# V is split one head ahead and loaded two heads ahead in a recurrent and attention kernel

## The edit

In GpSimd's stream the split of head d+1 now comes right after normalised p of head d, ahead of the group's other work; before, it waited for p of head d+2. SyncE issues the V load of head d+2 behind the transposes of head d; before, that of head d+1. In steps 1 and 2 the store of the last V rows comes behind the load. The low half of p stays on VectorE.

```diff
--- before.py
+++ after.py
@@ -384,16 +384,15 @@
                 sp.wait_ge(v_out[n % 2][0], 16 * (NBL // 2))
             load_values(0)
             load_values(1)
-            turn(0)
-            for d in range(1, HEADS):
+            for d in range(HEADS):
                 turn(d)
-                if d < 3:
-                    store_values(NBL - 3 + d, 1)
-                if d + 1 == H // 2:
+                if d + 2 == H // 2:
                     for n in (NBL - 2, NBL - 1):
                         sp.wait_ge(v_out[n % 2][1], 16 * (NBL // 2))
-                if d + 1 < HEADS:
-                    load_values(d + 1)
+                if d + 2 < HEADS:
+                    load_values(d + 2)
+                if 0 < d < 3:
+                    store_values(NBL - 3 + d, 1)
 
             for g in range(NG - 1):
                 sp.wait_ge(f_out, g * QUAD + QUAD)
@@ -491,19 +490,22 @@
                 pool.wait_ge(v_h, d + 1)
                 gtt(v_lo[:, d % 3, :], v_full[:, d % 2, :], v_hi[:, d % 3, :], sub).then_inc(v_l, 1)
 
+            value_split(0)
             for d in range(HEADS):
+                g, i = d // H, d % H
+                pool.wait_ge(s_pn, d + 1)
+                if d + 1 < HEADS:
+                    value_split(d + 1)
                 if d >= H and (d + 1) % H == VAR:
                     norm_rstd(d // H - 1)
-                value_split(d)
-                g, i = (d + 2) // H, (d + 2) % H
-                if d + 2 < HEADS:
-                    pool.wait_ge(s_pn, d + 3)
                 if g > 0 and i in REST:
                     bias_rest(g - 1, REST[i])
                 if g > 0 and i in SUM:
                     sum_rest(g - 1, SUM[i])
                 if g > 1 and i in LOW:
                     norm_low(g - 2, LOW[i])
+            for k in range(KD):
+                norm_low(NG - 2, k)
             norm_rstd(NG - 1)
             for k in range(KD):
                 norm_low(NG - 1, k)
```

## The program it belongs to

```python
x = x + gru(cond, x)                      # 128 sequential steps, 256 features
x1 = ln(x) * (1 + scale1) + shift1        # 16 sequences of 128 rows
q, k, v = split(x1 @ qkv_w + qkv_b)       # 16 heads of 128
attn = softmax(q @ k.T * 128 ** -0.5)     # per sequence and head, 128 x 128
x = x + gate1 * ((attn @ v) @ out_w + out_b)
x2 = ln(x) * (1 + scale2) + shift2
x = x + gate2 * (gelu(x2 @ ffn_w1 + ffn_b1) @ ffn_w2 + ffn_b2)
```

## Baseline

| what | value |
| --- | --- |
| median of 3 runs | 894.47 us (893.2 to 898.67) |
| the profiled execution | 891.98 us, span 890.2 us |
| TensorE matmul busy | 747.3 us, 84% |
| VectorE busy | 556.5 us, 63% |
| ScalarE busy | 479.8 us, 54% |
| GpSimd busy | 246.7 us, 28% |
| mean granted TensorE clock | 0.954 of full |

### Its profile

The page is one execution under the profiler, slowest core; times in us unless marked ns, Lnnn a source line. Parts: engine busy times, 40 slices in busy tenths (PEclk is TensorE's granted clock), DMA queues, the critical chain, the costliest instruction groups (busy, mean ns, idle before and its releaser), DMA issues.

```text
span 890.2 us, 23603 instructions
## 1 busy us (share of the span) xinstructions
PE 747.3 (84%) x9324; PEld 511.2 (57%) x9324; DVE 556.5 (63%) x1487; ACT 479.8 (54%) x1621; POOL 246.7 (28%) x262
## 2 busy tenths in 40 slices
PE   6899999999999787877877776787667786879997
PEld 5788999998997544444444444444434443544445
DVE  5676666666666665555577664667665667663643
ACT  4455566556555555555555454565454554455453
POOL 1322322222221123223223423333332334241030
PEclk9899999999999999999999899999998999899999
DMA  6224344344332532232232222232222322220001
GB/s 200 85 67 139 87 110 139 91 110 130 95 103 74 134 92 72 71 72 71 71 72 72 54 66 67 61 70 66 72 54 65 73 68 63 60 54 7 25 25 48
DMA packets 116261, 70.17 MB, mean 79 GB/s; under 512 B 72075, under 2 KB 108087, under 8 KB 116151
## 3 DMA queue, kind: packets, MB, share of 16 engines
q1 hardware_dynamic: 115575, 67.09, 29.0%
q10 hardware_dynamic: 576, 1.57, 0.5%
HBM read 32.98 MB, written 18.87 MB: 58 GB/s over the span
## 4 chain that ended last, share of the span: by engine, by line
PE 80%; issue 15%; DVE 2%; DMA 1%; ACT 1%; SPq 0%; DVEq 0%; ACTq 0%
PE bank L520 21%; PE bank L521 19%; PE bank L522 19%; PE bank L625 9%; PE bank L540 5%; PE bank L633 4%; PE bank L527 1%; DVE h_hi L1244 1%; PE bank L592 1%; ACT zg L989 0%; PE bank L556 0%; DVE nu L1238 0%; DMA v_spill<-v_rows 0%; PE bank L549 0%; DMA x<-in_x 0%
## 5 line engine op out<-in xcount | busy, mean ns | idle before, releaser
L520 PE MATMUL bank<-pT_hi,v_hi 128*128 128x128 f16 x256 | 48.8, 226 | 123.9 <-issue 119.3
L1314 DVE TENSOR_REDUCE mx<-bank 128x4 f32<-128x512 f32 x64 | 44.3, 692 | 151.4 <-PE bank L522 151.4
L1042 ACT ACTIVATE prob<-bank,nmx 128x128 f32<-128x128 f32 x256 | 90.7, 369 | 57.4 <-DVE nmx L1317 57.4
L490 POOL CAST v_hi<-v_full 128x512 f16<-128x512 f32 x64 | 45.6, 712 | 260.4 <-DVE prob L1323 245.6
L625 PE MATMUL bank<-h_hi,whh_hi 128*128 128x16 f16 x1536 | 111.3, 173 | 7.1 <-DVE h_hi L1244 6.9
L1062 ACT ACTIVATE aT_hi<-bank,small 128x512 f16<-128x512 f32 x64 | 44.0, 687 | 131.9 <-PE bank L522 131.8
L520 PEld LDWEIGHTS bank<-pT_hi,v_hi 128*128 128x128 f16 x256 | 25.7, 100 | 152.9 <-issue 149.5
L625 PE MATMUL bank<-h_hi,whh_lo 128*128 128x16 f16 x1536 | 108.6, 172 | 1.1 <-issue 1.1
L520 PE MATMUL bank<-y_hi,w_hi 128*128 128x512 f16 x248 | 102.7, 414 | 0.0
L625 PEld LDWEIGHTS bank<-h_hi,whh_hi 128*128 128x128 f16 x1536 | 92.4, 97 | 17.7 <-DVE h_hi L1244 16.7
L521 PE MATMUL bank<-y_hi,w_lo 128*128 128x512 f16 x248 | 101.9, 411 | 0.0
(11 more groups left out here) (153 smaller groups left out, 2214.4 us busy)
## 6 DMA issues: line engine op xcount, KB each, us to landing
v_spill<-v_rows SPq DMA_DIRECT2D x32, 512.0 KB, 3.9
v_full<-v_spill SPq DMA_DIRECT2D x64, 256.0 KB, 2.9
stage<-in_weights SPq DMA_DIRECT2D x16, 640.0 KB, 4.1
x<-in_x SPq DMA_DIRECT2D x16, 128.0 KB, 4.1
out<-xr SPq DMA_DIRECT2D x3, 512.0 KB, 3.1
xr<-in_ada_r SPq DMA_DIRECT2D x1, 1024.0 KB, 7.7
pT_hi<-p_hi SPq DMA_TRANSPOSE x64, 2.4
pT_lo<-p_lo SPq DMA_TRANSPOSE x64, 2.5
```

What stands on the lines that cost most here:

```text
L490: nc.gpsimd.tensor_copy(v_hi[:, d % 3, :], v_full[:, d % 2, :]).then_inc(v_h, 1)
L520: mm(ps, w[0], a[0], start=start, stop=False, skip_group_check=True)
L1042: op = nc.scalar.activation(prob[:, d % 2, j, :], bank[3][:, j * T:(j + 1) * T], ACT.Exp, bias=nmx[:, j:j + 1], scale=SCALE, accum_out=den ...
L1314: nc.vector.reduce_max(mx[:, :], bank[3][:, :].rearrange("p (j s) -> p j s", j=QUAD), AX.X).then_inc(s_mx, 1)
```

## Timing with the edit

New time over old: 0.8473, so faster.

The kernel after takes 758.19 us in the median (756.77 to 758.86), against 893.84 us for the kernel before in the same session. The ratio is 0.8473, with a 95% interval from 0.8437 to 0.8509: 135.7 us less. The profiled executions have spans of 754.9 and 890.2 us.

The account below looks back on a forecast made before the run. The prediction took the closed loop of product, scores, softmax, split and product to bound each attention step. Saving 2.2 us over about 60 steps, 132 us, gave 894 - 132 = 762, rounded to 760 us, between 742 and 785 us.

Parts of the forecast that it names:

- The 2.0 us of wait per step: Attention stage, before each product of p and V: TensorE's idle wait for GpSimd's split of V, 2.0 us a step, goes.
- The mean step of 5.8 us over about 60 steps: Attention stage: mean step falls from 8.0 to 5.8 us, 2.2 us saved over about 60 steps, 132 us.
- The share of the clock: TensorE in attention steps: 6.0 us of work in the mean step against 5.39 plain, partly lower clock; some comes back.
- VectorE as the next limit: Attention steps: VectorE's chain with scores and hand-over 4.9 us, close to TensorE's 5.39 us; little slack with norm work.
- The rival that would have made it slower: Attention steps: V load runs into the next transposes, p late by more than 2.0 us, about 905 us; slower: chance 0.01.

## Afterwards

### Why the prediction was right

**The main cause.** In every attention step of the kernel before but the first two and the last, TensorE waited for GpSimd to split V of the head that it was about to multiply, and GpSimd started that split only when the softmax of the following head was normalised. Product, scores, softmax, split and product again were one closed loop, 7.41 us long in a plain step; in these 61 steps the product began 0.1 us after the split's last subtract ended. Moving the split two steps forward opened the loop: V of a head is now split 6.9 to 9.8 us before its product (from head 1 on), some one and a half steps, and the steps without norm work take 5.42 us in the mean, the shortest 5.22 us. The proof is in what extra work on the split costs: one more subtract of v_lo per head costs 97.6 us in the kernel before (992.4 us) and 12.7 us in the kernel after (770.9 us). With the split moved alone and the V loads in their old order the kernel takes 768.0 us, against 893.8 before and 758.2 after; with the loads moved alone it takes 896.3 us, no change.

**The 2.0 us of wait per step.** This was the main term of the prediction, read from TensorE's idle time before the product of p and V, and put down to the split. The idle time went from 90.2 us before 45 heads to 0.3 us before 52. The term was right. What is left of a plain step is a little less than the 5.39 us that the prediction put on TensorE: 5.22 us. The idle time is counted from the drawn end of the matmul before, and a matmul of 512 columns is drawn 0.38 us long while the next one starts 0.22 us behind it; these 0.16 us are no work of a step.

**The mean step of 5.8 us over about 60 steps.** Measured: 5.83 us, down from 7.95 us, over 63. The saving of 2.12 us a step, 133.9 us in the trace, stands beside the predicted 2.2 us and 132 us.

**The share of the clock.** The prediction took 0.2 us a step on top of the wait, from part of the slower clock coming back, less what the steps with norm work lose. The clock did rise, from 0.954 to 0.991, and TensorE's busy time fell by 31 us. But little of this is gain. With 8 needless matmuls put into each gap of the kernel before, the clock stood at 0.984, and that kernel took 886.0 us: 8.6 us less than before, or about 0.14 us a step. The added matmuls have a small price too: a plain step takes 7.46 us with them instead of 7.41, about 3 us in all. So the clock is worth some 12 us here, as an estimate from these two figures. The rest of the slower matmuls had been hidden: a step that waits for GpSimd at its end doesn't get longer when TensorE's work behind the scores ends later. In the step of the kernel before that starts at 356.89 us, TensorE ran at 0.50 of full clock from 357.9 to 360.9 us. TensorE's idle time before the next product shrank from 2.03 to 0.79 us, and the step took 7.85 us, only 0.44 us more than a plain one. What does count is the low clock between the product and the scores: in the kernel with the doubled subtract it made one step 1.21 us longer. TensorE's clock follows how it is used here: idle gaps filled, clock up to 0.984; gaps wider, as with the doubled subtract, clock down to 0.905. The Trainium skill, "TensorE: Matmul & The Clock Gate", Part 1, says that a hardware monitor sets the clock by how busy the engine has recently been; these kernels agree with it.

**VectorE as the next limit.** This step missed in part. The prediction put VectorE's chain at 4.9 us, below TensorE's 5.39 us, and left it short only in steps with norm work. It ended the chain at the low half of the keys, and VectorE still has the low half of p to do before the next maximum. In the plain step of the kernel before:

```profile
422.60 0.69 DVE L1328 TENSOR_TENSOR p_lo<-prob,p_hi 128x512 f16<-128x512 f32 x1
```

From the maximum at 418.53 to 422.60 + 0.69 = 423.29 us that is 4.76 us of VectorE without scores or hand-over in it, some 0.5 us short of TensorE's 5.22 us, and an operation that takes 0.6 us longer uses this up. In the kernel after the chain that ended last runs through VectorE and ScalarE in long stretches; one step of it, with norm work (st), and the start of the next (start us, us, what):

```profile
430.65 0.60 DVE mx L1316
...
431.28 0.18 DVE nmx L1319
...
431.75 1.25 ACT prob L1044 x7
...
433.02 0.19 DVE rden L1323
...
433.23 0.70 DVE prob L1325
...
433.95 0.64 ACT p_hi L1037
...
434.62 0.69 DVE p_lo L1330
435.31 0.67 DVE st L1279 x2
435.98 0.60 DVE mx L1316
```

No TensorE row stands in it. The whole chain of the kernel after is 64% TensorE, 18% VectorE and 12% ScalarE, where that of the kernel before was 80% TensorE and 2% VectorE. From 400 to 460 us VectorE is busy 55.58 of 60 us:

```profile
400.00:460.00 60.00, 56.72 (x445) 33.20 (x443) 55.58 (x103) 41.68 (x129) 25.10 (x25) 1.00 0.44 91
```

(Window, length, busy time of PE, PEld, DVE, ACT and POOL, granted clock, DMA share, GB/s.) So the mean step ends at 5.83 us. The 17 steps from head 1 to head 18, without norm work, have a mean of 5.42 us, 0.2 us above the shortest; the 44 from head 18 to head 62 have (663.14 - 403.92) / 44 = 5.89 us. Most of the loss thus lies in the groups with norm work, where the prediction had put it, and a part in steps where it had seen slack. One cost the change brings itself, in both: GpSimd's split now meets VectorE's operations on the chain. The small negation of the maximum (nmx) took 0.17 us per head before and takes 0.44 us now, 16.9 us more over 64 heads, which hadn't been foreseen. The total came out right because the 0.2 us allowed for clock less norm work was near the 0.12 us found (2.12 us a step less 2.0 us of wait), not because each of its parts was known. To that extent the closeness of the number is luck.

**The rival that would have made it slower**, V loads that run into the transposes, didn't come. The transposes of the high half of p land in 2.5 us instead of 2.4 us by the medians of the page, and TensorE's wait for transposed p before that product is 0.2 us from 360 to 660 us. With the loads moved alone those transposes did land later, 3.1 us in the median, and the time stayed at 896.3 us.

### What to carry to other kernels

Look at what an engine with a low busy share waits for before each piece: GpSimd was 28% busy and set the length of every step, since its work was released by the step after the one that needed it. A test that settles such a question is to do the suspected work twice, in the kernel before and after. TensorE time at the lower clock is not gain to be had when a wait behind it absorbs it; count only what lies on the loop, and read the gain from the wait.

### What the runs showed that was not expected

GpSimd and VectorE hold each other up, and in the cases looked at the price falls on the one that starts second. Timeline of the kernel after, 505 to 508 us:

```profile
505.24 0.83 POOL L489 CAST v_hi<-v_full 128x512 f16<-128x512 f32 x1 [4.48 <-issue]
...
505.52 0.68 DVE L1316 TENSOR_REDUCE mx<-bank 128x4 f32<-128x512 f32 x1
506.15 1.15 POOL L491 TENSOR_TENSOR v_lo<-v_full,v_hi 128x512 f16<-128x512 f32 x1
506.24 1.09 DVE L1319 TENSOR_SCALAR nmx<-mx 128x4 f32<-128x4 f32 x1
507.24 0.74 DVE L1334 SCALAR_TENSOR_TENSOR four<-bank,small,four 128x512 f16<-128x512 f32 x1
507.36 0.37 ACT L1044 ACTIVATE prob<-bank,nmx 128x128 f32<-128x128 f32 x1 [2.00 <-DVE nmx L1319]
```

An operation of 4 columns, 0.17 us when alone, takes 1.09 us: it ends at 507.33, just behind GpSimd's subtract at 507.30, and ScalarE's exponentials wait for it. The maximum, which reads a PSUM bank, takes its usual 0.68 us beside GpSimd's cast. Over the whole span the small operation, in the kernels before and after:

```profile
L1317 DVE TENSOR_SCALAR nmx<-mx 128x4 f32<-128x4 f32 x64 | 11.1, 173 | 2.2
```

```profile
L1319 DVE TENSOR_SCALAR nmx<-mx 128x4 f32<-128x4 f32 x64 | 28.0, 438 | 2.2
```

The Trainium skill, "SBUF — State Buffer", section "Who interferes with whom", says that VectorE in its 2-port modes and GpSimd contend for one pair of ports, and that the one that issues first has it for the whole instruction while the other blocks. The trace agrees with that rule: the operation that starts second ends with the other's end, however small it is. The reverse order is seen too, though not as a full block: GpSimd's subtract takes 1.15 us alone and 1.64 us when it starts 0.06 us behind VectorE's low half of p (422.60 and 422.66 us in a plain step of the kernel before), 0.49 us more, where the 0.63 us left of VectorE's operation would be the full block.

How much of the 5.83 us step such meetings cost wasn't tried by a run of its own.

The load two heads ahead earns its 9.8 us away from TensorE. Without it GpSimd comes to its norm work one split later, and VectorE waits 5.0 us for it in three steps.
